# A routed expert block: three tables of expert tiles in place of two, and a loop entered on the first two

**Profile.** The page is one execution under the profiler, slowest core; times in us unless marked ns, Lnnn a source line. Parts: engine busy times, 40 slices in busy tenths (PEclk is TensorE's granted clock), DMA queues, the critical chain, the costliest instruction groups (busy, mean ns, idle before and its releaser), DMA issues.

```text
span 190.3 us, 4920 instructions
## 1 busy us (share of the span) xinstructions
PE 159.2 (84%) x1122; PEld 138.7 (73%) x1123; DVE 107.2 (56%) x548; ACT 103.1 (54%) x278; POOL 91.5 (48%) x101
## 2 busy tenths in 40 slices
PE   0988959997546669899999999999999999993950
PEld 0426438762435668799999999999999999953950
DVE  0233789767596651575656565666566666510482
ACT  2373486444522303546566877777777777520083
POOL 5059420762777778445454545455545454540000
PEclk9999995556655555999999999999999999999795
DMA  4799999981112224222222121222221121007714
GB/s 153 206 310 249 389 427 415 418 358 46 61 64 83 80 84 125 76 71 61 71 65 72 35 64 39 76 59 61 59 70 52 57 76 55 0 2 194 248 57 165
DMA packets 16813, 25.00 MB, mean 131 GB/s; under 512 B 2800, under 2 KB 12152, under 8 KB 15648
## 3 DMA queue, kind: packets, MB, share of 16 engines
q1 hardware_dynamic: 13472, 19.36, 31.2%
q0 software_dynamic: 3040, 5.26, 8.1%
q10 hardware_dynamic: 288, 0.23, 0.4%
HBM read 17.48 MB, written 8.34 MB: 136 GB/s over the span
## 4 chain that ended last, share of the span: by engine, by line
PE 68%; DVE 12%; issue 7%; ACT 4%; POOL 3%; DMA 3%; POOLq 0%; DVEq 0%; ACTq 0%; SPq 0%
PE bank L1114 22%; PE bank L1126 22%; PE bank L1017 3%; PE bank L1102 3%; PE bank L984 3%; PE bank L993 2%; PE bank L1133 2%; ACT h_beta L485 2%; PE bank L1074 2%; PE bank L1006 2%; DVE bst L617 2%; PE bank L1159 2%; DVE v_sb L645 2%; DMA h_sb<-y_rows 2%; DVE z_sb L642 1%
## 5 line engine op out<-in xcount | busy, mean ns | idle before, releaser
L544 POOL DMA_INDIRECT y_rows<-yo,dst x47 | 46.2, 982 | 45.2 <-DVE yo L810 44.9
L1114 PE MATMUL bank<-xt,w_now 128*128 128x128 f32 x376 | 50.4, 277 | 0.6 <-DVE xt L794 0.5
L1126 PE MATMUL bank<-w_sb,hid 128*128 x376 | 49.5, 275 | 0.0
L1114 PEld LDWEIGHTS bank<-xt,w_now 128*128 128x128 f32 x376 | 45.6, 192 | 1.5 <-DVE xt L794 0.9
L1126 PEld LDWEIGHTS bank<-w_sb,hid 128*128 128x128 f32 x376 | 45.7, 192 | 0.0
L449 ACT ACTIVATE hid<-bank,by_q 128x128 f32<-128x128 f32 x94 | 29.4, 364 | 27.1 <-PE bank L1114 27.0
L533 POOL DMA_INDIRECT x_rows<-x_rows,slot x32 | 31.9, 996 | 19.9 <-DVE slot L697 11.1
L810 DVE TENSOR_TENSOR yo<-bank,b_sb 128x128 f32<-128x128 f32 x47 | 13.7, 292 | 31.5 <-PE bank L1126 31.4
L800 DVE TENSOR_SCALAR hid<-bank,by_q 128x128 f32<-128x128 f32 x94 | 30.2, 347 | 1.9 <-PE bank L1114 1.2
L444 ACT ACTIVATE w_now<-w_sb 128x512 f32 x47 | 29.5, 628 | 1.9 <-issue 1.7
L794 DVE COPY xt<-bank 128x128 f32<-128x128 f32 x47 | 13.3, 283 | 5.1 <-PE bank L1102 4.2
(11 more groups left out here) (150 smaller groups left out, 214.8 us busy)
## 6 DMA issues: line engine op xcount, KB each, us to landing
w_sb<-w SPq DMA_DIRECT2D x8, 1024.0 KB, 14.0
xg<-x_rows SPq DMA_DIRECT2D x47, 65.0 KB, 1.8
x_rows<-pad_rows SPq DMA_DIRECT2D x1, 1040.0 KB, 7.8
ht_sb<-h_t SPq DMA_DIRECT2D x4, 256.0 KB, 3.9
h_sb<-h SPq DMA_DIRECT2D x4, 256.0 KB, 5.5
b_sb<-b SPq DMA_DIRECT2D x1, 1024.0 KB, 24.2
h_sb<-y_rows SPq DMA_DIRECT2D x4, 256.0 KB, 5.4
ht_sb<-y_rows SPq DMA_DIRECT2D x4, 256.0 KB, 5.6
```

Of the source, the lines that this page charges most:

```text
L544: nc.gpsimd.indirect_dma_start(y_rows[:, :], bass.IndirectOffsetOnAxis(ap=dst[:, q:q + 1], axis=0), yo[:, q % DEPTH, :], None, bounds_chec ...
L1114: ins = nc.tensor.matmul(ps_h[half][:, (c % 2) * P:(c % 2 + 1) * P], w1_now[:, k % 2, c * P:(c + 1) * P], xt[:, k % 2, :], start=True, sto ...
L1126: ins = nc.tensor.matmul(ps_y[k % 2][:, 0:D], hid[:, k % 2, c, :], w2_sb[:, bass.ds(e * F + c * P, P)], start=c == 0, stop=c == FC - 1)
```

**Timings so far.**

| what | value |
|---|---|
| time, median of 3 runs | 191.69 us (190.01 to 192.08) |
| profiled execution: its time / its span | 192.17 us / 190.3 us |
| TensorE busy | 159.2 us (84%) |
| VectorE, ScalarE, GpSimd busy | 107.2, 103.1, 91.5 us |
| chain that ended last, by engine | PE 68%, DVE 12%, issue 7%, ACT 4%, POOL 3%, DMA 3% |
| mean granted clock of TensorE | 0.862 |

**Computes.**

```python
x = L0_attn_h                                   # (8, 256, 128): 2048 tokens of 128
x = _layernorm(x + attn(x))                     # 8 heads of 16, additive scores, an inner layernorm
# the feed-forward part, 16 experts ("banks"), 2 for each token
logits = einsum('bsd,de->bse', x, Wr) + br
topv, topi = top_k(softmax(logits), 2)
gate = sum(one_hot(topi, 16) * topv[..., None], axis=-2)
h = relu(einsum('bsd,edh->bseh', x, W1) + b1)   # hidden width 512
y = einsum('bseh,ehm->bsem', h, W2) + b2
x = _layernorm(x + einsum('bse,bsem->bsm', gate, y))
```

**Modification.** The fourth chunk of four token tiles becomes two of two, so that there are six chunks. Three tables are made: expert tiles 0 to 3 once 10 token tiles are ranked, 4 to 7 once 12 are, the other 39 once all 16 are. TensorE and VectorE still wait for two tables, which are now the two small ones; the third table's products and vector work stand in steps 1 to 3 of the loop, the subtractions for the gates in step 4, their exponential in step 5 and the gates in step 6. The idle matmuls are gone. The order of the pieces on every engine ahead of the loop is another.

```diff
-CHUNKS = ((0, 2), (2, 2), (4, 4), (8, 4), (12, 4))
+CHUNKS = ((0, 2), (2, 2), (4, 4), (8, 2), (10, 2), (12, 4))
 NCH = len(CHUNKS)
-EARLY = NCH - 2
+NR = 3
+EARLY = NCH - NR
@@
 QE = 8
+Q0 = 4
-IDLE = 9
-TABLE_COLS = ((0, QE), (QE, Q))
+TABLE_COLS = ((0, Q0), (Q0, QE), (QE, Q))
@@ sync
             sp.wait_ge(tiles_ready, 1)
             first_at = [address(q) for q in range(DEPTH)]
-            sp.wait_ge(dispatched[0], 16 * K2 * CHUNKS[NCH - 1][0])
+            sp.wait_ge(dispatched[0], 16 * K2 * CHUNKS[EARLY + 1][0])
             for q, at in enumerate(first_at):
                 sp.dma_start(xg[:, q, :], x_rows[bass.ds(at, P), 0:W]).then_inc(x_in[q], 16)
+            sp.wait_ge(tiles_ready, 2)
+            sp.wait_ge(dispatched[1], 16 * K2 * CHUNKS[EARLY + 1][1])
             for q in range(DEPTH, QE):
                 fetch(q, q % DEPTH)
-            sp.wait_ge(tiles_ready, 2)
-            sp.wait_ge(dispatched[1], 16 * K2 * CHUNKS[NCH - 1][1])
+            sp.wait_ge(tiles_ready, 3)
+            sp.wait_ge(dispatched[2], 16 * K2 * CHUNKS[EARLY + 2][1])
@@ scalar, in step
+                if known(q) and q == Q0 - 1:
+                    act.wait_ge(by_q_ready, 2)
+                if known(q) and q == Q0 + 1:
+                    act.wait_ge(exin_ready, 1)
+                    nc.scalar.activation(exo[:, :, :], exin[:, :, :], ACT.Exp).then_inc(exo_ready, 1)
                 if known(q) and q == QE - 1:
-                    act.wait_ge(by_q_ready, 2)
+                    act.wait_ge(by_q_ready, 3)
                     act.wait_ge(gates_ready, 1)
@@ gpsimd
-            subtract(0); subtract(1); add_beta(0); add_beta(1); add_beta(2); add_beta(3); subtract(2); subtract(3)
-            dispatch(0); dispatch(1); dispatch(2); dispatch(3); dispatch(4)
+            add_beta(0); subtract(0); add_beta(1); subtract(1); add_beta(2); add_beta(3); subtract(2); subtract(3)
+            dispatch(0); dispatch(1); dispatch(2); dispatch(3); dispatch(4); dispatch(5)
@@ vector
-            leaky(0); leaky(1); scores_r(0); leaky(2); turn_col(0); scores_l(0); leaky(3); pool_h(0); apart(0)
-            scale_(0); centre_gate(0); spread_high(0); moments1(0); scores_r(1); scaling1(0); moments1(1); affine(0)
+            leaky(0); leaky(1); scores_r(0); turn_col(0); leaky(2); leaky(3); pool_h(0); apart(0); scores_l(0)
+            spread_high(0); centre_gate(0); scale_(0); moments1(0); scores_r(1); scaling1(0); moments1(1); affine(0)
...
-            count(0); logits(4); offsets(0); scaling2(4); rows(0); rank(4); count(1); tables(0); offsets(1); rows(1)
+            scaling1(5); moments2(4); rank(3); count(0); affine(5); scaling2(4); logits(4); moments2(5); rank(4)
+            offsets(0); rows(0); count(1); logits(5); tables(0); scaling2(5); offsets(1); rows(1); rank(5); count(2)
             tables(1)
@@ vector, in step
-                if known(q) and q == 2:
+                if known(q) and q == 1:
+                    offsets(NR - 1)
+                    rows(NR - 1)
+                if known(q) and q == 3:
+                    tables(NR - 1)
+                if known(q) and q == 4:
+                    scores()
+                if known(q) and q == 6:
                     gates()
+                if known(q) and q == QE - 1:
+                    dve.wait_ge(by_q_ready, 3)
@@ tensor
...
-            mix(4); rank(2); turn(3); logits(3); rank(3); turn(4); logits(4); offsets(0); rank(4); tables(0)
-            rows(0); offsets(1); tables(1); rows(1)
+            mix(4); carry_h(5); rank(2); mix(5); turn(3); logits(3); turn(4); rank(3); logits(4); offsets(0)
+            turn(5); rank(4); logits(5); rows(0); tables(0); offsets(1); rank(5); tables(1); rows(1)
@@
             pe.wait_ge(w_in, 16 * (E // 2 + 1))
             pe.wait_ge(by_q_ready, 2)
-            for _ in range(IDLE):
-                nc.tensor.matmul(ps_x[:, 0:P], ident, ident, start=True, stop=True)
             turn_x(0, 0, 0)
             up(0, 0)
             turn_x(1, 1, 0)
@@ tensor, in step
+                if known(q) and q == 1:
+                    offsets(NR - 1)
+                if known(q) and q == 2:
+                    tables(NR - 1)
+                    rows(NR - 1)
+                if known(q) and q == QE - 1:
+                    pe.wait_ge(by_q_ready, 3)
```

More of the change, by code:

```diff
@@ L80, in shape_constants @@
     put("tile_floor", P * e + P + REGION * p)
-    put("tile", q - QE * (q >= QE))
-    put("tile_rows", P * (q - QE * (q >= QE)))
+    begins = sum(lo * ((q >= lo) & (q < hi)) for lo, hi in TABLE_COLS)
+    put("tile", q - begins)
+    put("tile_rows", P * (q - begins))
     put("first_row", REGION * p + P)
@@ L156, in routed_block @@
         pad_rows = sb("pad_rows", [P, W])
[L157 to L163, removed]
+        cnt = sb("cnt", [E, NR])
+        ntl = sb("ntl", [E, NR])
+        rest = sb("rest", [E, NR])
+        done = sb("done", [E, NR - 1])
+        taken = sb("taken", [E, 1])
+        offs = sb("offs", [E, NR, 2])
+        lead = sb("lead", [E, NR])
+        base_row = sb("base_row", [E, NR])
         last_row = sb("last_row", [E, 1])
-        junk_e = sb("junk_e", [E, 2, E])
+        junk_e = sb("junk_e", [E, NR, E])
         from_q = sb("from_q", [E, Q])
@@ L197, in routed_block @@
         ps_r, ps_l, ps_sr, ps_sl, ps_small = bk[0:2], (bk[7], bk[6], bk[0], bk[1]), bk[2], bk[3], bk[4]
-        ps_chunk = (bk[5], bk[6], bk[0], bk[1], bk[3])
+        ps_chunk = (bk[5], bk[6], bk[0], bk[1], bk[2], bk[3])
         ps_lg, ps_rank = bk[7][:, 0:TC * E], bk[7][:, 128:128 + E * (TC + 1)]
         ps_count = bk[7][:, 128 + E * TC:128 + E * (TC + 1)]
-        ps_table, ps_byq = (bk[4], bk[5]), (bk[2], bk[6])
+        ps_table, ps_byq = (bk[4], bk[4], bk[5]), (bk[6], bk[6], bk[6])
         ps_gate = bk[7][:, 480:480 + E]
@@ L232, in routed_block @@
         slot_ready, pads_ready, pads_out = sem("slot_ready"), sem("pads_ready"), sem("pads_out")
-        dispatched = [sem(f"dispatched{r}") for r in range(2)]
+        dispatched = [sem(f"dispatched{r}") for r in range(NR)]
         ntl_ready, off_ready, hot_ready, hot_row_ready, rows_summed, by_q_summed, tiles_ready, by_q_ready, offs_read = (
@@ L428, in turned @@
                 nc.scalar.activation(x1t[:, c % 2, 0:k * P], ps_chunk[c][:, 0:k * P], ACT.Copy).then_inc(x1t_copied, 1)
[L430 to L436, removed]
+            low(0); low(1); rel(0); rel(1); col_exp(0); low(2); low(3); rel(2); row_exp(0); spread_low(0); dev1(0)
+            col_exp(1); norm1(0); dev1(1); rel(3); norm1(1); dev2(0); turned(0); dev1(2); norm2(0); norm1(2)
+            turned(1); dev2(1); norm2(1); dev2(2); row_exp(1); turned(2); spread_low(1); dev1(3); norm1(3); norm2(2)
+            dev1(4); dev2(3); turned(3); norm1(4); dev1(5); norm2(3); turned(4); norm1(5); dev2(4); norm2(4)
+            turned(5); dev2(5); norm2(5)
             held = [act.alloc_register(f"act_bank{k}") for k in range(2)]
@@ L530, in dispatch @@
                     pool.wait_ge(pads_out, 16)
+                r = max(0, c - EARLY)
                 for t in range(t0, t0 + n):
@@ L534, in dispatch @@
                                                      bass.IndirectOffsetOnAxis(ap=slot[:, k:k + 1], axis=0),
-                                                     x1_rows[:, t, :], None).then_inc(dispatched[c // (NCH - 1)], 16)
-            subtract(0); subtract(1); add_beta(0); add_beta(1); add_beta(2); add_beta(3); subtract(2); subtract(3)
-            dispatch(0); dispatch(1); dispatch(2); dispatch(3); dispatch(4)
+                                                     x1_rows[:, t, :], None).then_inc(dispatched[r], 16)
+            add_beta(0); subtract(0); add_beta(1); subtract(1); add_beta(2); add_beta(3); subtract(2); subtract(3)
+            dispatch(0); dispatch(1); dispatch(2); dispatch(3); dispatch(4); dispatch(5)
             for q in range(Q):
@@ L706, in count @@
                 dve.wait_ge(rank_read, EARLY + 1 + r)
-                link(nc.vector.scalar_tensor_tensor(junk_e[:, r, :], views[("full_floor", "tile_floor")[r]][0:E, :],
+                link(nc.vector.scalar_tensor_tensor(junk_e[:, r, :], views["full_floor" if r < NR - 1 else "tile_floor"][0:E, :],
                                                     cnt[:, r:r + 1], ones[0:E, 0:E], ALU.is_lt, ALU.mult,
@@ L712, in count @@
                 else:
-                    nc.vector.tensor_tensor(rest[:, r:r + 1], ntl[:, r:r + 1], done[:, :],
+                    nc.vector.tensor_tensor(rest[:, r:r + 1], ntl[:, r:r + 1], done[:, r - 1:r],
                                             ALU.subtract).then_inc(ntl_ready, 1)
@@ L722, in offsets @@
                 link(nc.vector.tensor_scalar(from_q[:, lo:hi], iota, offs[:, r, 0:1], None, ALU.is_ge))
-                if r == 0:
+                if r < NR - 1:
                     nc.vector.scalar_tensor_tensor(hot[:, lo:hi], iota, offs[:, r, 1:2], from_q[:, lo:hi], ALU.is_lt,
```

(52 more changed lines are left out.)

**Predicted.** Bound: a half-clock TensorE, VectorE and ScalarE ping-pong before the first expert tile, TensorE from there. Entry 8 us earlier, mostly not kept: 2.3 + 0.5 to 1 = about 3 us gained, so 189.0 us, range 186.0 to 192.0.

**After the run.** New time over old: 0.9887, so faster.

| what | before | after |
|---|---|---|
| time, median of 10 runs taken side by side | 192.01 us | 188.95 us |
| ratio, 95% interval | | 0.9887 [0.9845, 0.9929] |
| profiled execution: its time / its span | 192.17 / 190.3 us | 189.62 / 187.8 us |
| TensorE / VectorE busy | 159.2 / 107.2 us | 161.8 / 111.5 us |
| first up product (line L1114, after L1140) | 76.59 us | 67.50 us |

What follows compares the result with a forecast made beforehand.

Steps and rivals of the forecast that it cites:

- The sum: Lead kept when the clock rises: pipeline filling 2.3 us plus 0.5 to 1 us of tiles, about 3 us.
- the filling of the pipeline: At the start of the expert-tile loop: work done before the clock rises near 76 us, put at 2.3 us.
- a half to one tile: Expert-tile work in the loop done by the clock's rise near 76 us, added as 0.5 to 1 us.
- The entry: Start of the expert-tile loop: near 68 us instead of 75.90, 8 us earlier, most of it not kept.
- the 1 us for one more chunk: Ahead of the loop: the extra chunk was put at 1 us of delay to the entry.
- The clock: TensorE's clock around loop entry: nothing lifts it ahead of the tiles, so it rises near 76 us again.
- The third table: In loop steps 1 to 3: large table's products about 3.2 us at half clock, with about 1 us of gaps.
- GpSimd: Its scatters to the experts still end near 78.67 us; output buffers return after four results, so they cost little.
- The first 45 us: Ahead of the loop: the reordering of this stretch was taken as neutral.

**Why the prediction was right.**

It said 189.0 us, by an entry of the loop that comes 8 us earlier and gives most of it back. The measured time is 188.95 us against 192.01, and the main cause is the third, large table (39 expert tiles) that stands inside the loop instead of ahead of it. With that table alone moved back ahead of the loop, and all else of the change kept, the kernel took 191.84 us, ratio to the kernel before 0.9984 [0.995, 1.0018], against 0.9887 [0.9845, 0.9929] with the change whole: no gain was left that can be measured. The mechanism was right; that the number met the measured one so closely is in part luck, since its terms were off in both directions, as follows.

**The sum.** The prediction took the lead as what would be done when the clock rises: the filling of the pipeline, 2.3 us, and a half to one tile. It added the tiles as 0.5 to 1 us, but at its own 1.89 us for a tile they are 0.9 to 1.9, and the sum is 3.2 to 4.2 instead of "about 3". By the medians 3.06 us were gained, by the spans of the two profiled executions 2.5.

**The entry.** Forecast near 68; the first transpose of an expert tile came at 66.58 us, against 75.90. The chain behind it was as read: after the last chunk's choices a rank, eight matmuls for the four-tile table (1.80 us) and two row sums (0.42 and 0.44 us), 4.9 us in all where 4.5 had been put. The term that missed is the 1 us for one more chunk: the choices stood at 61.65, 0.75 us earlier than before (62.40) and not 1 us later. Of the 9.32 us, 4.18 were the idle matmuls, 0.75 the earlier choices, and the remaining 4.4 the large table, less what the finer chunks add to its chain.

**What the idle matmuls were worth.** Taken out of the kernel before alone, they gave 1.5 us by the down products, first and last, and 190.24 us, ratio 0.995 [0.9898, 1.0002]; put back into the changed kernel they cost 1.8 us at the last down product and 1.0 us by the medians (189.97 against 188.95). So they occupy 4.18 us and return 2.4 to 3.2, by a clock that is up when the first tiles run and, in the kernel before, by covering ScalarE's exponential and weight copy. The prediction counted them in the earlier entry and did not price them apart; the runs do.

**The clock.** The prediction held that nothing would lift the clock ahead of the tiles, and that it would rise near 76. The granted clock was 0.50 (1.2 GHz) until about 74.3 us and full (2.4 GHz) from there to the end of the loop; the rise came 1.7 us earlier than forecast. The Trainium skill's page "TensorE: Matmul & The Clock Gate", in the section "What's actually happening", says that "the default state is throttled, and activity releases the throttle"; that the clock rose once the loop's products followed one another agrees with it, though TensorE was shown busy from 34 to 46 us too and the clock stayed at 0.50. The price is seen in the tiles: first transpose to first down product took 5.86 us (66.58 to 72.44) at half clock, and 3.69 (75.90 to 79.59) where the idle matmuls had gone ahead; the first down product took 1.71 us instead of 0.89.

**The third table.** It was priced at 3.2 us of products at half clock and about 1 us of gaps in steps 1 to 3. By the time TensorE came to it, at 76.39, the clock was full: the products took 1.68 us (1.01, 0.45 and 0.22) and the two short ones ahead of them 0.19, with no gap on TensorE. VectorE's part showed a little later: the down products of tiles 3 and 4 were 2.26 us apart (81.12 to 83.38) where the steady loop has 1.89, behind the table's copies in step 3; with the table ahead of the loop they were 1.89 apart. That is 2.2 us in all where 4.2 had been put: this term was nearly twice too dear.

**What was missed.** The gates were moved from step 2 to step 6, and ScalarE's wait for them stands ahead of its copy of the weights for expert tile 8. VectorE finished the gates at 87.92; ScalarE stood from 86.25 to 87.95, and TensorE could begin that tile's up product only at 89.15. Between tiles 6 and 7 the lead shrank by about 0.8 us. With the wait moved to the first use of the gates the stretch from tile 2 to tile 7 was 0.44 us shorter; that kernel took 188.23 us, but its interval overlaps that of the changed kernel, so that only the chain shows the gain.

The lead of the changed kernel, from the first transpose on:

| at | lead, us | what took the difference |
|---|---|---|
| first transpose | 9.32 | |
| down product of tile 0 | 7.15 | 2.17: the pipeline fills at half clock |
| of tile 2 | 4.16 | 0.82: a down product at half clock; 1.87: the third table's products; 0.30: two slower transposes |
| of tile 7 | 2.88 | 0.8: the gates and the wait for them; about 0.5 in steps 4 and 5, where the scores and their exponential now stand. The gap of 0.37 behind the table's copies does not show here, since the kernel before has one as long behind its gates in step 2 |
| the last | 2.55 | |

So an entry too cautious by 1.4 us, a clock that rose 1.7 us earlier than put and a table too dear stood against a stall not seen and a filling of the pipeline at half clock.

**GpSimd.** Its scatters of rows were forecast to cost little. They ended at 77.03, the first result was made at 74.30 and scattered at 77.34, and nothing waited for it.

**The first 45 us**, taken as neutral: not settled. The kernel with six chunks, the new order, no idle matmuls and everything ahead of the loop took 191.56 us, the kernel before without idle matmuls 190.24, and their intervals overlap. In the five profiled kernels with six chunks the last chunk's choices stood at 61.2 to 62.0 us, in the two with five at 62.4 and 62.5, so the new order may win 0.4 to 1.3 us there, which a third table ahead of the loop takes back.

**What to carry to other kernels.**

A loop needs only the part of a table that its first steps read: a small table that can be made early, and the large one inside the first steps, took about 4.4 of the 9.3 us off the entry here (the idle matmuls were 4.2 of them). Price such a move by the clock at which the first steps will run, since those 9.3 us were worth 2.5 at the end; and ask of every wait that moves into the loop whether it stands ahead of something that the next tile needs, as a wait for the gates, five steps before their first use, cost about 0.4 us here.

**What the runs showed of the hardware.**

A busy TensorE did not always have the full clock. In the changed kernel its windows show it busy in all of the time from 34 to 46 us and the granted clock at 0.50:

```profile
34.00:36.00 2.00, 2.00 (x11) 0.50 0.97 406
...
44.00:46.00 2.00, 2.00 (x9) 0.50 0.24 78
46.00:48.00 2.00, 1.44 (x5) 0.50 0.00 0
```

The kernel before, in much the same work, had 1.00 between 46 and 48 us, so that its half clock between 28 and 76 us had one break. The order of the work does not decide this alone: the changed kernel with only ScalarE's wait for the gates moved runs the same instructions ahead of the loop, and in its profiled execution the clock did rise there.

```profile
44.00:46.00 2.00, 2.00 (x10) 0.66 0.33 113
46.00:48.00 2.00, 1.16 (x7) 1.00 0.00 0
```

Nor did the windows from 58 to 66 us of the changed kernel, with TensorE busy for 1.78 to 2.00 of each 2 us, lift its clock. The ends of matmuls are modelled in these records, so a window shown as full may be less full than it looks. The clock, then, can differ between executions of the same instructions, and with it the stretches read from a single profiled execution. Why it rose in one execution and not in the other stays open.
